# Double-buffered inputs, an interleaved ternary layer and a regrouped final pass in a four-stage transformer kernel

**Profile.** How to read it: one execution, slowest core, us unless ns; L and a number is a source line. 1 busy time by engine, 2 the same in 40 slices (tenths; PEclk the granted TensorE clock), 3 DMA queues, 4 the chain that set the end, 5 groups by cost and what they waited for, 6 DMA issues and landing times. The chain is left out here.

```text
span 2466.0 us, 52984 instructions
## 1 busy us (share of the span) xinstructions
PE 1786.6 (72%) x22308; PEld 1362.8 (55%) x22308; DVE 1276.3 (52%) x2423; ACT 819.8 (33%) x1484; POOL 563.4 (23%) x523
## 2 busy tenths in 40 slices
PE   5888889647745588788978897788367566666663
PEld 3666667446643366566757675666245444444442
DVE  5655556377742366566656675666277621111113
ACT  2444445322313144344534433343055511111110
POOL 2111111000002011011101110001100068888880
PEclk8999899878868588778878886887676679898895
DMA  6667667221223412322242214110121146565656
GB/s 137 124 123 126 130 118 126 48 76 51 77 79 115 92 46 61 72 62 66 58 81 70 66 43 81 28 30 23 41 85 58 68 122 124 120 132 121 128 104 207
DMA packets 234054, 216.71 MB, mean 88 GB/s; under 512 B 62724, under 2 KB 212718, under 8 KB 233312
## 3 DMA queue, kind: packets, MB, share of 16 engines
q1 hardware_dynamic: 200224, 179.01, 31.0%
q0 software_dynamic: 24576, 27.05, 6.6%
q10 hardware_dynamic: 9024, 7.35, 0.9%
HBM read 147.08 MB, written 72.45 MB: 89 GB/s over the span
## 5 line engine op out<-in xcount | busy, mean ns | idle before, releaser
L1257 DVE TENSOR_TENSOR r_score<-r_ps_s,r_score 128x512 f32<-128x512 f32 x256 | 172.6, 689 | 66.4 <-PE r_ps_s L1507 62.3
L2063 DVE TENSOR_TENSOR e_hT<-e_sil,e_ps_gu 128x256 f32<-128x256 f32 x64 | 27.0, 422 | 324.0 <-ACT e_sil L2085 318.8
L1236 DVE TENSOR_TENSOR r_score<-r_score,r_ps_t 128x1024 f32<-128x1024 f32 x128 | 154.7, 1218 | 48.1 <-PE r_ps_t L1487 46.5
L1347 ACT ACTIVATE r_score<-r_ps_s 128x512 f32<-128x512 f32 x256 | 145.9, 613 | 101.2 <-PE r_ps_s L1476 100.0
L1476 PE MATMUL r_ps_s<-r_q,r_rk 96*128 96x64 bf16 x2048 | 148.4, 236 | 25.5 <-DMA r_q<-parts_scratch 12.8
L2092 ACT ACTIVATE e_y<-e_ps_y,e_rows 128x256 f32<-128x256 f32 x128 | 53.6, 470 | 325.4 <-DMA base_scratch<-e_y,k_token 166.0
L326 DVE TENSOR_REDUCE a_row_max<-a_ps_max 128x2 f32<-128x512 f32 (+1 forms) x192 | 130.0, 684 | 61.2 <-PE a_ps_max L476 44.6
L1476 PEld LDWEIGHTS r_ps_s<-r_q,r_rk 96*128 96x128 bf16 x2048 | 128.1, 119 | 54.3 <-ACT r_score L1347 24.1
L2024 POOL DMA_INDIRECT e_rows<-rows_w_scratch,k_token x128 | 134.9, 1054 | 98.0 <-DVE e_h_last L2051 59.2
L418 ACT ACTIVATE a_p<-a_ps_exp 128x512 f32<-128x512 f32 x192 | 111.9, 595 | 130.1 <-PE a_ps_exp L497 105.1
L1507 PE MATMUL r_ps_s<-r_q,r_k 96*128 96x64 bf16 x2048 | 114.3, 202 | 45.4 <-DMA r_k<-parts_scratch 29.9
(11 more groups left out here) (298 smaller groups left out, 4183.8 us busy)
## 6 DMA issues: line engine op xcount, KB each, us to landing
a_q<-parts_scratch SPq DMA_DIRECT2D x96, 128.0 KB, 4.1
a_k<-parts_scratch SPq DMA_DIRECT2D x96, 128.0 KB, 6.8
r_q<-parts_scratch SPq DMA_DIRECT2D x96, 128.0 KB, 3.1
e_wg<-in_L_ffn_expert_wg SPq DMA_DIRECT2D x64, 128.0 KB, 2.4
e_wu<-in_L_ffn_expert_wu SPq DMA_DIRECT2D x64, 128.0 KB, 3.0
e_wd<-in_L_ffn_expert_wd SPq DMA_DIRECT2D x64, 128.0 KB, 3.3
r_k<-parts_scratch SPq DMA_DIRECT2D x4, 1536.0 KB, 15.3
rows_w_scratch<-m_row SPq DMA_DIRECT2D x8, 640.0 KB, 3.2
```

The lines of the kernel that those rows point to most:

```text
L1236: dve.tensor_tensor(part, part, bcast(ps_t[m % 2][:], NT), ALU.add).then_inc(shifted, 1)
L1257: dve.tensor_tensor(part, ps_s[c % 2][:].rearrange("p (c e q) -> p c q e", c=4, e=2), part, ALU.add).then_inc(added, 1)
L1347: act.activation(by_query[1 - par][:, c // 8, :, q0:q0 + 8, :], ps_s[c % 2][:].rearrange("p (q c e) -> p c q e", c=HC, e=2), ACT.Copy).the ...
```

**Timings so far.**

| what | value |
|---|---|
| median of 3 runs | 2470.19 us (2457.3 to 2471.6) |
| profiled execution: its own time, its span | 2468.03 us, 2466.0 us |
| mean granted TensorE clock | 0.809 |
| busy over the span: TensorE, VectorE, ScalarE, GpSimd | 1786.6, 1276.3, 819.8, 563.4 us |
| causal layer: last TensorE product starts; 16 sequences | 477.0 us; maxima from 47.1 to 449.5 us |
| ternary layer: first and last product chunk start | 519.9 us, 711.8 us |
| blanking of seven row buffers on VectorE ahead of the first gather | 7 x 592 ns, 1982.2 to 1986.3 us |
| final pass: first load issued; last sum starts | 2409.1 us; 2461.9 us |

**Reference program.**

```python
x = x + tanh(g_xattn[0]) * causal_attention(layernorm(x), ctx, ctx)   # 16 heads of 16
x = x + tanh(g_ffn[0])   * ternary_ffn(layernorm(x))   # relu(x @ q(W1).T + b1) @ q(W2).T + b2, F = 1024
x = x + tanh(g_xattn[1]) * relative_attention(layernorm(x), ctx, ctx)
x = x + tanh(g_ffn[1])   * expert_ffn(layernorm(x))    # 64 experts, 8 for each token, one shared
# q(W) = clip(round(W / (mean|W| + 1e-5)), -1, 1)
```

**Patch.**

- Causal layer: x_in and ctx_in get two buffers each. The load of sequence i+5 is issued in the step that before loaded i+4. The turn of the maxima moves from slot 12 to 13, and the normalising from 13 to 14.
- Ternary layer: the loop is unrolled. In one step the eight chunks of the first product of round r alternate with eight half tiles of the second product of round r-1. ScalarE computes the relu in fp32 into one of four buffers, VectorE copies it to the high part, and GpSimd subtracts to make the low part. High, low and transposed parts get two buffers.
- Expert layer: the row buffers are blanked on GpSimd in the stage before. The final pass has four buffers in place of two, and a partition holds four rows in a run.

```diff
-        MOMENTS, NORMAL, SHIFT = 9, 13, 12
+        MOMENTS, NORMAL, SHIFT = 9, 14, 13
...
+                if load is not None:
+                    if load >= 2:
+                        sp.wait_ge(projected, START + FILLS * (load - 2) + QK)
+                    load_rows(load)
...
# ternary, GpSimd
+                for f in range(NF):
+                    if up:
+                        pool.wait_ge(h_hi_ready, START + r * NF + f + 1)
+                        pool.tensor_tensor(h_lo[r % 2][:, f, :], h32[f % RH][:], h_hi[r % 2][:, f, :].bitcast(F32), ALU.subtract)\
+                            .then_inc(h_lo_ready, 1)
# ternary, VectorE
-                    dve.tensor_scalar(h32[f % 2][:], ps_h[f % NH][:], b1_col[:, f:f + 1], 0.0, ALU.add, ALU.max)\
-                        .then_inc(relu_ready, 1)
-                    dve.tensor_tensor(h_lo[:, f, :], h32[f % 2][:], h_hi[:, f, :].bitcast(F32), ALU.subtract)\
-                        .then_inc(h_lo_ready, 1)
+                        dve.wait_ge(relu_ready, START + r * NF + f + 1)
+                        dve.tensor_copy(h_hi[r % 2][:, f, :], h32[f % RH][:]).then_inc(h_hi_ready, 1)
# ternary, ScalarE
-                    act.activation(h_hi[:, f, :], ps_h[f % NH][:], ACT.Relu, bias=b1_col[:, f:f + 1]).then_inc(h_hi_ready, 1)
+                        act.activation(h32[f % RH][:], ps_h[f % NH][:], ACT.Relu, bias=b1_col[:, f:f + 1]).then_inc(relu_ready, 1)
# ternary, TensorE
-                pe.wait_ge(h_lo_ready, START + r * NF + NF)
+                    if down:
+                        t, first = f // 2, f % 2 * NF // 2
+                        if first == 0:
+                            pe.wait_ge(out_ready, START + (r - 1) * G + t - 1)
+                        if t == 0:
+                            pe.wait_ge(h_lo_ready, START + (r - 1) * NF + first + NF // 2)
+                        for k in range(first, first + NF // 2):
+                            for part in (h_hi, h_lo):
+                                ins = pe.matmul(ps_out[t % 2][:, 0:D], part[(r - 1) % 2][:, k, t * P:(t + 1) * P], w2_q[:, k, :],
...
# experts
+            for u in range(ROWS):
+                pool.memset(rows[u][:], 0.0).then_inc(blanked, 1)
...
-            for u in range(ROWS):
-                dve.memset(rows[u][:], 0.0).then_inc(blanked, 1)
...
+        NB = 4
+        sum0, sum1 = ([sb(f"{n}{i}", [P, G, D], F32) for i in range(NB)] for n in ("sum0_", "sum1_"))
...
-        sum_rows = [a.rearrange("(r g p) d -> r p g d", g=G, p=P) for a in sums]
+        sum_rows = [a.rearrange("(r p g) d -> r p g d", g=G, p=P) for a in sums]
```

More of the change, by code:

```diff
@@ L87, in causal_attention @@
         gate, tanh_g = sb("gate", [P, 2], F32), sb("tanh_g", [P, 2], F32)
-        x_in, ctx_in = sb("x_in", [P, NT, D], F32), sb("ctx_in", [P, NT, D], F32)
+        x_in, ctx_in = ([sb(f"{n}{i}", [P, NT, D], F32) for i in range(2)] for n in ("x_in", "ctx_in"))
         stats, moments, rstd = sb("stats", [P, NT, 6], F32), sb("moments", [P, NT, 2], F32), sb("rstd", [P, NT], F32)
@@ L117, in causal_attention @@
         pool_step, tick = sem("pool_step"), sem("tick")
-        ctx_loaded, x_loaded, stats_done, moments_done = (sem(n) for n in ("ctx_loaded", "x_loaded", "stats_done", "moments_done"))
+        ctx_loaded, x_loaded = ([sem(f"{n}{i}") for i in range(2)] for n in ("ctx_loaded", "x_loaded"))
+        stats_done, moments_done = sem("stats_done"), sem("moments_done")
         var_ready, rstd_ready, xn_ready = sem("var_ready"), sem("rstd_ready"), sem("xn_ready")
@@ L185, in pack_parts, with load_rows, step @@
                         .then_inc(packed_out, 16)
-            def step(i, max_of, exp_of, read, fill, norm, tail):
+            def load_rows(b):
+                sp.dma_start(ctx_in[b % 2][:], c_rows[b]).then_inc(ctx_loaded[b % 2], 16)
+                sp.dma_start(x_in[b % 2][:], x_rows[b]).then_inc(x_loaded[b % 2], 16)
+            load_rows(0)
+            def step(i, max_of, exp_of, read, load, fill, norm, tail):
                 if tail is not None:
@@ L602, in ternary_ffn @@
         stats, moments, rstd = sb("stats", [P, G, 6], F32), sb("moments", [P, G, 2], F32), sb("rstd", [P, G], F32)
-        xT_hi, xT_lo = sb("xT_hi", [P, ND, N], F32R), sb("xT_lo", [P, ND, N], F32R)
-        h32 = [sb(f"h32_{i}", [P, N], F32) for i in range(2)]
-        h_hi, h_lo = sb("h_hi", [P, NF, N], F32R), sb("h_lo", [P, NF, N], F32R)
+        xT_hi, xT_lo = ([sb(f"{n}{i}", [P, ND, N], F32R) for i in range(2)] for n in ("xT_hi", "xT_lo"))
+        RH = 4
+        h32 = [sb(f"h32_{i}", [P, N], F32) for i in range(RH)]
+        h_hi, h_lo = ([sb(f"{n}{i}", [P, NF, N], F32R) for i in range(2)] for n in ("h_hi", "h_lo"))
         ps_turn = [pb(f"ps_turn{i}", [P, 512], F32) for i in range(2)]
@@ L625, in ternary_ffn, with run @@
         block = stack.enter_context(nc.Block())
[L627 to L633, removed]
+        BASE, NORMAL, TURN, HIGH, LOW, MOMENTS = 0, 1, 3, 4, 5, 7
+        def run(step):
+            for r in range(R + 1):
+                step(r, up=r < R, down=r >= 1, turn_next=r + 1 < R, moments_of=r + 2 if r + 2 < R else None)
         @block.sync
@@ L644, in _, with step @@
             sp.dma_start(gate[:], g_ffn.partition_broadcast(P)).then_inc(const_loaded, 16)
-            sp.dma_start(x_in[0][:], x_rows[0]).then_inc(x_loaded[0], 16)
+            for r in range(2):
+                sp.dma_start(x_in[r][:], x_rows[r]).then_inc(x_loaded[r], 16)
             sp.wait_ge(const_made, START + 4)
[L648 to L658, removed]
+            def step(r, up, down, turn_next, moments_of):
+                if r + 2 < R:
+                    sp.wait_ge(base_ready, START + r + 1)
+                    sp.dma_start(x_in[r % 2][:], x_rows[r + 2]).then_inc(x_loaded[r % 2], 16)
+                if up:
+                    sp.dma_start(blank[r], zeros[:]).then_inc(zeroed, 16)
+                if down:
+                    sp.wait_ge(out_ready, START + r * G)
+                    sp.dma_start(o_rows[r - 1], x_out[(r - 1) % 2][:]).then_inc(out_written[(r - 1) % 2], 16)
+            run(step)
             for par in range(2):
@@ L672, in _, with invert, step @@
             pool.wait_ge(const_made, START + 4)
-            with pool.Fori(0, R) as r:
+            def invert(r):
                 pool.wait_ge(var_ready, START + r + 1)
                 pool.tensor_tensor(rstd[:], moments[:, :, 1], neg_half[:], ALU.pow).then_inc(rstd_ready, 1)
+            for r in range(2):
+                invert(r)
+            def step(r, up, down, turn_next, moments_of):
+                for f in range(NF):
+                    if up:
+                        pool.wait_ge(h_hi_ready, START + r * NF + f + 1)
+                        pool.tensor_tensor(h_lo[r % 2][:, f, :], h32[f % RH][:], h_hi[r % 2][:, f, :].bitcast(F32), ALU.subtract)\
+                            .then_inc(h_lo_ready, 1)
+                    if moments_of is not None and f == MOMENTS:
+                        invert(moments_of)
+            run(step)
         @block.vector
@@ L699, in _, with take_moments @@
             dve.wait_ge(weights_ready, START + 3)
-            def normalise(pair, par):
-                r = 2 * pair + par
-                dve.wait_ge(x_loaded[par], START + pair * 16 + 16)
+            def take_moments(r):
+                dve.wait_ge(x_loaded[r % 2], START + r // 2 * 16 + 16)
                 for t in range(G):
-                    dve.bn_stats(stats[:, t, :], x_in[par][:, t, :]).then_inc(stats_done, 1)
+                    dve.bn_stats(stats[:, t, :], x_in[r % 2][:, t, :]).then_inc(stats_done, 1)
                 dve.wait_ge(stats_done, START + r * G + G)
@@ L711, in normalise, with take_base @@
                 dve.tensor_scalar(moments[:, :, 1], moments[:, :, 1], EPS, None, ALU.add).then_inc(var_ready, 1)
+            def normalise(r):
                 dve.wait_ge(rstd_ready, START + r + 1)
+                dve.wait_ge(turned, START + r * ND)
                 for t in range(G):
-                    dve.tensor_scalar(xn[:, t, :], x_in[par][:, t, :], moments[:, t, 0:1], rstd[:, t:t + 1],
+                    dve.tensor_scalar(xn[:, t, :], x_in[r % 2][:, t, :], moments[:, t, 0:1], rstd[:, t:t + 1],
                                       ALU.subtract, ALU.mult).then_inc(xn_ready, 1)
-                dve.wait_ge(out_written[par], START + pair * 16)
-                dve.tensor_tensor(x_out[par][:], x_in[par][:], bcast(b2_row[:], G), ALU.add).then_inc(base_ready, 1)
+            def take_base(r):
+                dve.wait_ge(out_written[r % 2], START + r // 2 * 16)
+                dve.tensor_tensor(x_out[r % 2][:], x_in[r % 2][:], bcast(b2_row[:], G), ALU.add).then_inc(base_ready, 1)
             def low_parts(r):
@@ L722, in low_parts, with step @@
                     dve.wait_ge(hi_copied, START + r * ND + n + 1)
-                    dve.tensor_tensor(xT_lo[:, n, :], ps_turn[n][:], xT_hi[:, n, :].bitcast(F32), ALU.subtract)\
```

(109 more changed lines are left out.)

35 lines of the change are left out of this document (13 added, 22 removed).

**Predicted.** The prediction took TensorE to bound the ternary layer, with waits to remove there, in the causal layer and in the final pass. 2470 - 50 - 30 - 12 - 4 = 2374 us, put at 2378, range 2335 to 2422.

**After the run.** The edit saved 5.6% of the run time.

The changed kernel took 2329.62 us (median of 4 runs, 2327.82 to 2335.57) against 2466.76 us for the kernel before on the same occasions (4 runs, 2457.3 to 2471.6): ratio 0.9444, 95% interval 0.9409 to 0.9479, 137 us less. The profiled execution took 2330.6 us with a span of 2328.8 us.

A forecast was written before the change was run, and what follows sets the result against it.

The forecast's parts named there:

- held back 18 us: Causal layer: 48 us if all counted, put at 30 because DMA issue and later shift rows would hold part back.
- Ternary layer, forecast 50: Ternary layer: eight rounds come to 132 us against 192, with 10 us kept back: 50 us less.
- The main step: Ternary layer: TensorE's eight gaps before the second product, 41.0 us in all, should close in the new order.
- 10 us kept back: Ternary layer: allowance of 10 us for the start, the drain and GpSimd's subtractions.
- One step on the way: Ternary layer: VectorE sheds two of its three PSUM-paced passes per chunk, helping the gaps close.
- Causal layer, forecast 30: Causal layer: second buffer removes VectorE's 3.6 us wait per sequence, later slot hides TensorE's 3.2 us: 30 us less.
- Final pass, forecast 12: Final pass: loads wait about 4.5 us per round; with four buffers, 3.8 us of sums or transfers set pace: 12 us less.
- Blanking, forecast 4: Expert layer: the blanking takes 4 us off the start of the gathers.
- Relative layer, forecast 0: Relative layer: no term in the forecast's sum, so no change in its time.
- The strongest way to the other side: Ternary layer: GpSimd subtractions over 3 us each, 25 us a round; with late shift rows 2485 us; slower by over 1% 0.02.

**Why the forecast missed its range, though its direction held.**

The changed kernel took 2329.6 us against 2466.8 (ratio 0.944). The forecast started from 2470 us and took off 50 us for the ternary layer, 30 for the causal layer, 12 for the final pass and 4 for the blanking, 96 in all. That gives 2374; it was put at 2378, with a range from 2335 to 2422. The main cause of the gain is that in two layers TensorE no longer stands still and then runs at 1.2 GHz: 50.7 us came from the ternary layer and 49.8 us from the causal layer, of 137. The forecast missed because it held back 18 us in the causal layer that nothing took, put a layer that became 13 us shorter at nothing, and sized the final pass 6 us too small. None of these alone takes the time out of the range; together they do.

**Ternary layer, forecast 50, measured 50.7.** The main step, that TensorE's gaps ahead of the second product would close, was right. TensorE's idle time there fell from 41.0 to 0.9 us, and the mean of a matmul from 338 to 281 ns. The granted clock was 0.83 in the stretch from 620 to 660 us before, and 1.00 from 486 to 612 us after. By the Trainium skill, "TensorE: Matmul & The Clock Gate", section "HAM oscillation — how this bites in real kernels", waits between bursts of matmuls make each burst start at the low clock, and the traces agree. Eight rounds of 16.5 us with 10 us kept back are 142 us; from first chunk to last instruction the layer took 141.2 us in place of 191.9.

One step on the way was wrong, and that it did no harm is luck: VectorE was to shed two of three passes per chunk that read the matmul's bank in PSUM. In the kernel before it had two passes per chunk, the relu from the bank (745 ns) and the subtraction in SBUF (692 ns), and after the change it has one, the copy (598 ns).

The forecast credited both the new order and VectorE's shed work without weighing them, and they are not equal. With the order kept and the old split of the work, the layer took 161.2 us, VectorE busy 15.62 of 16 us. With the new split and the rounds apart, the gap ahead of the second product was back at 30.8 us; GpSimd's subtraction takes 1.4 us a chunk where VectorE's took 0.69. That layer took 216.0 us, 24 more than before, but the transposes, put within the first product there, waited 22.2 us of it. So the slow engine pays only where the order hides it.

The copy and the subtraction also hold each other up. VectorE's copy has a median of 427 ns but a mean of 598 and a longest of 1519 ns, GpSimd's subtraction takes 1267 ns at least and 2196 at most. The trace shows how: 31 of the 64 copies began while a subtraction was running, and each of them ended 0.28 to 0.43 us after that subtraction had ended, whenever it began; the other 33 took 411 to 428 ns. By the Trainium skill, "SBUF — State Buffer", section "SBUF: two separate sides", VectorE and GpSimd share one port pair, and a GpSimd operation or a VectorE operation that needs it locks it for its whole instruction. The ends of the copies agree with that.

**Causal layer, forecast 30, measured 49.8: the term that was mis-sized.** The forecast had the right stall (VectorE works in order, so its wait for x held up the maxima and then TensorE) and put it at 48 us if all of it counted. Then it held 18 us back for DMA issue and for the shift rows that go out a slot later. That step failed. The shift rows cost TensorE 5.3 us in 300 us, and DMA, at a share of 0.70 to 0.77 from 100 to 350 us in place of 0.62 to 0.73, held nothing back that shows. That 48 comes so near to 49.8 is luck in part, for the sum left out the clock. From the first to the last product for the maxima TensorE's idle time fell by 35 us, and its busy time for the same work by 15, as the granted clock rose from 0.93 to 0.99.

The input buffers did this alone. With both buffers and the old slots the kernel took 2331.2 us and the layer's end came at 476.4 us; with the later slots and single buffers it took 2375.3 us, and the end came at 520.1, as before the change (519.9). The forecast also gave the later slot a share, to hide TensorE's wait at the turn. It has none that can be measured: with the buffers and the old slot that wait was 0.6 us a sequence, not 3.2, and four kernels with the buffers and the later slot reached the end between 470.1 and 477.2 us. No run parted the buffer of x from that of the context; the wait that went away was VectorE's for x.

**Final pass, forecast 12, measured 18.** The mechanism was right, a wait for a free buffer ahead of each load; its size was off. The forecast let 3.8 us of sums or the transfers set the pace. The sums take 2.5 us a round (VectorE is busy 20.1 us in eight rounds), and VectorE still waits for loads, so the transfers set it: the pass fell from 56.9 to 38.9 us, with 323 GB/s from 2290 to 2329 us where the two-buffer pass moved 221. Four buffers alone, put into the kernel before, gave 39.8 us, and two buffers with the runs of four rows 57.3. The number of buffers gave all of it, the longer runs nothing that shows.

**Blanking, forecast 4, measured 3.1** to the first expert product.

**Relative layer, forecast 0, measured 13.4.** The forecast took a layer whose text does not change as one whose time does not change. This was its other failed step. In each kernel with the looped ternary layer ahead of it, this layer took 1026.8 to 1030.0 us; with the unrolled one, in five kernels, 1005.7 to 1013.9. Putting the old ternary layer back into the changed kernel brought 1030.0 us back. Its final pass differs too, but that comes later. So the code ahead makes the difference, not chance. The timelines show where it sits: TensorE stops within or between runs of like matmuls, longest in two or three places, and the profile names nothing that it waits for there ("issue"). The first such stop before the change cuts a run of 32 like matmuls into 15 and 17. Two such places each, before, then after, then with the old ternary layer in the changed kernel:

```profile
1032.06 0.69 PE L1556 MATMUL r_ps_b<-r_score,r_rv 128*32 128x64 f32 x17 [9.46 <-issue]
1263.54 0.44 PE L1556 MATMUL r_ps_b<-r_score,r_rv 128*32 128x64 f32 x7 [8.65 <-issue]
```

```profile
931.27 1.07 PE L1595 MATMUL r_ps_b<-r_score,r_rv 128*32 128x64 f32 x27 [4.62 <-issue]
1161.96 0.69 PE L1595 MATMUL r_ps_b<-r_score,r_rv 128*32 128x64 f32 x17 [5.02 <-issue]
```

```profile
984.17 0.69 PE L1562 MATMUL r_ps_b<-r_score,r_rv 128*32 128x64 f32 x17 [7.72 <-issue]
1216.38 0.44 PE L1562 MATMUL r_ps_b<-r_score,r_rv 128*32 128x64 f32 x7 [7.80 <-issue]
```

The waits of the layer sum them up, before and then after:

```profile
PE r_ps_b L1556 <- issue: 24.0, 6, 9.5
...
PE r_ps_t L1544 <- issue: 9.1, 2, 7.5
```

```profile
PE r_ps_b L1595 <- issue: 15.3, 4, 5.1
```

That is 33.1 us against 15.3, and 31.5 us (19.8 and 11.7) with the old ternary layer put back. During such a stop the clock falls as well: 0.50 from 1026 to 1034 us before.

The DMA records of the traces show what TensorE waits for. One queue, which the profile calls "instruction", carries single transfers of 16,384 bytes, and the first stop above ends just after one of them. Before the change, the issue of a large load of k rows ahead of that stop, and then the instruction queue from 1029 to 1031 us (packets, MB, share):

```profile
1016.07 0.32 SPq L1020 DMA_DIRECT2D r_k<-parts_scratch  x1
```

```profile
q8 instruction: 1, 0.02, 5.3%
```

The same holds for every stop of over 3.5 us in these runs of matmuls for which the profile names no cause, 21 in the eight traces. TensorE goes on 1.2 to 1.5 us after the instruction transfer has landed. That transfer starts 12.3 to 13.2 us after the issue of the load of k rows, whichever the kernel. Only the start of the stop moves: TensorE stops 6.5 to 8.6 us after that issue with the looped ternary layer, and 10.3 to 12.0 us after it with the unrolled one. So TensorE waits for its next block of instructions, and the form of the code ahead decides how early in the load it reaches the end of a block. The landing of the load itself fits worse: it comes 0.2 to 1.8 us before TensorE goes on. By the Trainium skill, "Advanced Engine Details and Errata", section "ISA Cache", instructions come in lines of 16 KB, 256 at a time, and the size of the transfers agrees. That the transfer is late because it stands behind the load is read from these times; no run moved the load, or the code by a known amount.

The terms of the forecast came to 96 us and the span lost 137. Of the 41 us between them the causal layer made 20, the relative layer 13, the final pass 6 and the experts 3. The strongest way to the other side, GpSimd at over 3 us a chunk, did not come: its mean was 1.39 us.

**What to carry to other kernels.**

When an in-order engine waits for a load in mid-pipeline, count the idle time of everything behind it and the low clock after it in full, and subtract contention only where a row shows it; second buffers for the inputs took 44 us out of this kernel where a later slot took nothing. Work may go to a slower engine once the order of the work hides it; without the new order the same move left a gap of 30.8 us in the layer. Leave an allowance of about a per cent for layers that a change doesn't touch: a different form of the code ahead of them moves the places where an engine waits for its next instructions, and such a wait is long where a large load is under way.

**What the runs showed of the hardware that was not expected.**

- TensorE stopped for 3.8 to 9.5 us at a time at two or three places of an unchanged layer, and went on 1.2 to 1.5 us after a transfer of 16,384 bytes on the instruction queue had landed (21 stops in eight traces). The stops with nothing named as their cause came to 31 to 33 us in total with the looped ternary layer ahead, and to 13 to 15 us in the kernels with the unrolled one.
- A VectorE copy of 128x512 that began while a GpSimd subtraction was running ended 0.28 to 0.43 us after the subtraction, and took up to 1519 ns; one that began at another time took 411 to 428 ns.
- A change of slots that shortened one wait lengthened another: with single buffers and later slots, TensorE's wait at the turn fell from 35.3 to 27.5 us over 100 to 400 us, VectorE's wait for x rose from 36.4 to 62.3 us, and the layer's end did not move (519.9 and 520.1 us).
- The final pass took 57 us with two buffers and 39 to 40 with four, whether a partition read one row or four in a run.
